# Two-layer transformer: how the queries and keys reach the contraction rows of the score matmuls

## The diff under test

The projections now give queries and keys with the head dimension on the partitions. In layer 0 a single matmul does so; in layer 1 the query and key are normalized with tokens on the partitions and then transposed. The three parts are made in that form in `levels`, once for a batch, and 48 transfers a batch on SyncE's queue copy each part into every contraction row that needs it, in `QT` and `KT`. The maxima alone are transposed in a step (`max_rows`, one transpose), copied by ScalarE and sent by two transfers into three rows of `QT`. `s1` and `s2` read `QT` and `KT` directly, over 48 and 64 rows. The lists of the small tasks move to other turns, and layer 0 prepares a batch one batch ahead instead of two.

```diff
-        QK = sb("QK", [P, 4, 2, 2, SEQ], BF16)
-        Q2 = sb("Q2", [P, 2, 2, SEQ], BF16)
+        levels = sb("levels", [P, 2, 3, SEQ], BF16)
+        mrows = sb("mrows", [P, 2, P], BF16)
+        SLOTS = ((0, 0, 0, 1, 1, 2), (0, 1, 2, 0, 1, 0))
+        FILLS = 16 * 2 * 2 * len(SLOTS[0])
...
+        @block.sync
+        def _(sp):
+            def step(g, r):
...
+                if within(n - 1, STEPS):
+                    own, q0 = ((r - 1) // 4) % 2, 2 * ((r - 1) % 4)
+                    sp.wait_ge(mt_used, n)
+                    for k in range(2):
+                        sp.dma_start(QT[64 * k + 48:64 * k + 51, own, q0:q0 + 2, :], mrows[24 * k:24 * k + 24, (r - 1) % 2, :])\
+                          .then_inc(m_placed, 16)
+                if qd >= 2 and within(b + 1, BATCHES):
+                    half = qd - 2
+                    sp.wait_ge(parts_ready, b + 2)
+                    for a, tile in ((1, KT), (0, QT)):
+                        for k in range(2):
+                            of = slice(64 * k + 32 * half, 64 * k + 32 * half + 32)
+                            for slot, level in enumerate(SLOTS[a]):
+                                to = slice(64 * k + 8 * slot, 64 * k + 8 * slot + 8)
+                                sp.dma_start(tile[to, 1 - par, 4 * half:4 * half + 4, :], levels[of, a, level, :])\
+                                  .then_inc(filled[half], 16)
...
-                    rows = slice(64 * (j % 2), 64 * (j % 2) + 64)
-                    if u % 8 == 0:
-                        pe.wait_ge(t1_used, 2 * n + 1 + u // 8)
+                    rows = slice(64 * (j % 2), 64 * (j % 2) + 48)
+                    if u == 0 and qd % 2 == 0:
+                        pe.wait_ge(filled[qd // 2], FILLS * (b + 1))
...
                     if u == 0:
-                        pe.wait_ge(t2_used, n - 1)
+                        pe.wait_ge(m_placed, 32 * (n - 1))
...
-                def t1(pair):
...
-                    for which in (1, 0):
-                        for t in range(TILES):
...
-                            mm = pe.transpose(turns(r, 3 * pair)[:, which, t * P:(t + 1) * P], hs, w["identb"][:, :])
...
-                def t2():
...
-                    for pair in range(2):
...
-                        for t in range(TILES):
...
-                            mm = pe.transpose(turns(r, 2)[:, pair, t * P:(t + 1) * P], hs, w["identb"][:, :])
...
+                def max_rows():
...
+                    pe.wait_ge(m_ready, n)
+                    pe.transpose(turned_max(r), mcols[:, :], w["identb"][:, :])\
+                      .then_inc(mt_made, 1)
...
+                def query_key(use, a):
...
+                    src, weights = xnT[:, (par + lead) % 2, :], w["wk" if a else "wq"]
+                    if causal:
+                        projected(use, src, weights).then_inc(qp_made, 1)
+                    else:
+                        pe.matmul(misc(r, use), weights[:, :], src, start=True, stop=True).then_inc(qp_made, 1)
...
+                    if qd == 0 and use in (0, 2) and causal and within(b + 1, BATCHES):
...
+                        turned(use, lambda t: qk[:, a, t * P:(t + 1) * P]).then_inc(n_made, 1)
...
-                        act.activation(Q2[:, (r - 1) % 2, :, :], turns(r, 2), ACT.Copy).then_inc(t2_used, 1)
+                        act.activation(mrows[0:48, (r - 1) % 2, :], turned_max(r)[0:48, :], ACT.Copy).then_inc(mt_used, 1)
...
-                        dve.tensor_copy(QK[:, (r + 1) % 4, pair, :, :], turns(r, 3 * pair)).then_inc(t1_used, 1)
...
+                    c.link(pool.tensor_copy(high, turnedT[:, :, :]))
+                    c.link(pool.tensor_tensor(rest[:, :, :], turnedT[:, :, :], high, ALU.subtract))
...
+                    c.link(pool.tensor_copy(mid, rest[:, :, :]))
+                    c.link(pool.tensor_tensor(low, rest[:, :, :], mid, ALU.subtract))
...
             dve.memset(kept["vv"][:, :, :, :, :], 0.0).then_inc(kept_zero, 1)
...
+            for k in (32, 96):
+                dve.memset(kept["QT"][k:k + 32, :, :, :].rearrange("p a q t -> p (a q t)"), 0.0)
+                dve.memset(kept["KT"][k:k + 32, :, :, :].rearrange("p a q t -> p (a q t)"), 1.0)
```

More of the change, by code:

```diff
@@ L35 @@
 STEPS = BATCHES * QUADS
-SLOT = 64
-MCOL = 48
 HIDDEN = 384
@@ L171, in centers, with setup @@
     assert c.n == CENTER_LINKS
-def setup(nc, x_dram, x, w, mats, ints, tri, kept, center, heads, deep):
+def setup(nc, x_dram, x, w, mats, ints, tri, kept, center, packed, heads, deep):
     with ExitStack() as ctx:
@@ L264, in _ @@
             dve.wait_ge(kept_zero, 1)
+            dve.memset(kept["mcols"][:, :], 0.0)
+            for k in (32, 96):
+                dve.memset(kept["QT"][k:k + 32, :, :, :].rearrange("p a q t -> p (a q t)"), 0.0)
+                dve.memset(kept["KT"][k:k + 32, :, :, :].rearrange("p a q t -> p (a q t)"), 1.0)
             ones = kept["vv"][:, :, :, :, :].rearrange("p a t (s o j) c -> p (a t s) o j c", s=2, o=2)
@@ L271, in _ @@
                 dve.wait_ge(turned, k + 1)
-                if k in heads:
+                if k in packed:
+                    to = dst.rearrange("p (k s e o j) -> p k s e o j", k=2, s=2, e=HD, o=2)
+                    of = ps[:, k % 2, 0:P].rearrange("p (s j k o e) -> p k s e o j", s=2, j=2, k=2, o=2)
+                    for m in range(4):
+                        last = dve.tensor_copy(to[:, m // 2, m % 2, :, :, :], of[:, m // 2, m % 2, :, :, :])
+                    last.then_inc(taken, 1)
+                elif k in heads:
                     to = dst.rearrange("p (s o j e) -> p s o j e", s=2, o=2, j=4)
@@ L311, in attention @@
         S1, S2, O, M = (0, 1, 2), (3, 4), 6, (5, 7)
[L313 to L321, removed]
+        QT, KT, vv, nought = kept["QT"], kept["KT"], kept["vv"], kept["nought"]
         xn = sb("xn", [P, TILES, DIM], F32)
         xnT = sb("xnT", [P, 2, SEQ], F32)
-        qk = sb("qk", [P, 2, 2, SEQ], F32)
+        turnedT = sb("turnedT", [P, 2, SEQ], F32)
         rest = sb("rest", [P, 2, SEQ], F32)
-        QK = sb("QK", [P, 4, 2, 2, SEQ], BF16)
-        Q2 = sb("Q2", [P, 2, 2, SEQ], BF16)
+        levels = sb("levels", [P, 2, 3, SEQ], BF16)
         PT = sb("PT", [P, 2, TILES, 4, SEQ], F32)
         OT = sb("OT", [P, SEQ], F32)
-        nmax = sb("nmax", [P, 2, TILES, 4], F32)
-        nrest = sb("nrest", [P, TILES, 4], F32)
+        nmax = sb("nmax", [P, 2, 2, 2 * TILES], F32)
+        nrest = sb("nrest", [P, 2, 2 * TILES], F32)
+        mcols = kept["mcols"]
+        mparts = mcols[:, 0:48].rearrange("p (k l c) -> p k l c", k=2, l=3)
+        mrows = sb("mrows", [P, 2, P], BF16)
         rec = sb("rec", [P, TILES * 4, 2], F32)
         ao = sb("ao", [P, 2, TILES, DIM], F32)
+        spare = sb("spare", [P, TILES], F32)
         if causal:
+            qk = sb("qk", [P, 2, SEQ], F32)
+            squares = sb("squares", [P, 2, SEQ], F32)
             gvar = sb("gvar", [P, 2 * TILES * HEADS], F32)
@@ L344, in attention @@
         v_made, v_used = sem("v_made"), sem("v_used")
-        parts_ready = sem("parts_ready")
-        t1_made, t1_used = sem("t1_made"), sem("t1_used")
-        t2_made, t2_used = sem("t2_made"), sem("t2_used")
+        parts_ready, split_chain = sem("parts_ready"), sem("split_chain")
+        filled = [sem(f"filled{s}") for s in range(2)]
         s1_made, s1_used = sem("s1_made"), sem("s1_used")
         s2_made, exp_done = sem("s2_made"), sem("exp_done")
-        m_ready, xn_chain = sem("m_ready"), sem("xn_chain")
+        m_chain, m_ready = sem("m_chain"), sem("m_ready")
+        mt_made, mt_used, m_placed = sem("mt_made"), sem("mt_used"), sem("m_placed")
         av_done, ot_ready = sem("av_done"), sem("ot_ready")
@@ L353, in attention @@
         x_added = sem("x_added")
-        m_chain, split_chain = sem("m_chain"), sem("split_chain")
         if causal:
-            head_chain, pool_chain = sem("head_chain"), sem("pool_chain")
+            head_chain = sem("head_chain")
             squared, rstd_ready, qk_ready = sem("squared"), sem("rstd_ready"), sem("qk_ready")
+            n_made, n_used = sem("n_made"), sem("n_used")
             g_made, g_used = sem("g_made"), sem("g_used")
         HEAD_LINKS = 2 + RSQRT_LINKS
-        M_LINKS, SPLIT_LINKS, POOL_LINKS = 3, 3, 2
+        M_LINKS, SPLIT_LINKS = 3, 4
+        SLOTS = ((0, 0, 0, 1, 1, 2), (0, 1, 2, 0, 1, 0))
+        FILLS = 16 * 2 * 2 * len(SLOTS[0])
         def run(eng, step):
-            for n in range(-9, 16):
+            for n in range(-4 * lead, 8 * 2):
                 step(n // 8, n % 8)
@@ L369, in run @@
                     step(g, r)
-            for n in range(STEPS - 8, STEPS + 6):
+            for n in range(STEPS - 8, STEPS + (8 if causal else 4)):
                 step(n // 8, n % 8)
@@ L377, in first, with ring, freed @@
             return P * i if causal else 0
[L379 to L387, removed]
+        def ring(bank, u):
```

(171 more changed lines are left out.)

191 lines of the change are left out of this document (43 added, 148 removed).

## The program it belongs to

```python
def _L0_attn_ref(x, Wq, Wk, Wv):
    q = (x @ Wq.T).reshape(B, S, H, Hd)                       # k, v alike
    energy = jnp.einsum('bqhd,bkhd->bhqk', q, k)
    attn = jax.nn.softmax(energy / jnp.sqrt(jnp.float32(D)), axis=-1)
    return jnp.einsum('bhqk,bkhd->bqhd', attn, v).reshape(B, S, D)

def _L1_attn_ref(x, mask, Wq, Wk, Wv, gq, bq, gk, bk, Wo, bo):
    q = (x @ Wq.T).reshape(N, L, H, D).transpose(0, 2, 1, 3)  # k, v alike
    q, k = _layernorm(q, gq, bq), _layernorm(k, gk, bk)       # over the 8 numbers of a head
    scores = jnp.einsum('nhld,nhmd->nhlm', q, k)
    scores = jnp.where(causal, scores, NEG)
    attn = jax.nn.softmax(scores, axis=-1)
    return jnp.einsum('nhlm,nhmd->nhld', attn, v).transpose(0, 2, 1, 3).reshape(N, L, EMB) @ Wo.T + bo

x = x + _L0_attn_ref(_layernorm(x), ...)
x = x + _L0_ffn_ref(_layernorm(x), ...)
x = x + _L1_attn_ref(_layernorm(x), ...)
x = x + _L1_ffn_ref(x, ...)                                   # 8 experts, 2 loops
```

## The kernel as it stood

| | |
|---|---|
| median of 3 runs | 3077.34 us (3073.01 to 3078.91) |
| profiled execution: time, span | 3073.82 us, 3072.1 us |
| busy in the span: TensorE, VectorE, ScalarE, GpSimd | 2403.1, 2069.3, 1624.4, 1179.7 us |
| of 500 to 1100 us (most of it layer 0): TensorE, VectorE, ScalarE, GpSimd | 528.9, 463.4, 381.0, 127.1 us |
| of 1500 to 1700 us (layer 1): TensorE, VectorE, ScalarE, GpSimd | 174.9, 140.7, 119.9, 83.1 us |
| first and last maximum of the two attention layers begin at | 61.5 and 2070.5 us |
| mean granted TensorE clock, 500 to 1100 and 1500 to 1700 us | 0.97 and 0.98 |

### Its profile

How to read it: one execution, slowest core, us unless ns; L and a number is a source line. 1 busy time by engine, 2 the same in 40 slices (tenths; PEclk the granted TensorE clock), 3 DMA queues, 4 the chain that set the end, 5 groups by cost and what they waited for, 6 DMA issues and landing times. The chain is left out here.

```text
span 3072.1 us, 67241 instructions
## 1 busy us (share of the span) xinstructions
PE 2403.1 (78%) x20480; PEld 1290.9 (42%) x20481; DVE 2069.3 (67%) x5659; ACT 1624.4 (53%) x3484; POOL 1179.7 (38%) x1570
## 2 busy tenths in 40 slices
PE   4999988988997985999898898994179596886940
PEld 2333333333332553555555555552156364554620
DVE  5888877877885774777677677764667465564422
ACT  0677777767776221666565565662046354453520
POOL 4323323323320005353443443412524576675534
PEclk8899999999999996999999999996589798898975
DMA  2000000000000000000000000001122232332421
GB/s 70 1 1 1 1 2 2 1 2 2 1 1 1 0 0 1 2 2 2 3 2 3 3 2 3 2 2 54 40 79 89 77 108 87 98 107 83 125 65 53
DMA packets 128476, 90.37 MB, mean 29 GB/s; under 512 B 19472, under 2 KB 119952, under 8 KB 128144
## 3 DMA queue, kind: packets, MB, share of 16 engines
q0 software_dynamic: 16384, 33.59, 3.6%
q1 hardware_dynamic: 60960, 29.38, 3.4%
q10 hardware_dynamic: 50800, 23.17, 2.6%
HBM read 44.13 MB, written 41.94 MB: 28 GB/s over the span
## 5 line engine op out<-in xcount | busy, mean ns | idle before, releaser
L650 DVE TENSOR_REDUCE l_nmax<-l_ps 128x1 f32<-128x512 f32 (+3 forms) x2048 | 1128.0, 585 | 396.8 <-PE l_ps L448 233.7
L592 ACT ACTIVATE l_PT<-l_ps 128x512 f32<-128x512 f32 (+3 forms) x2048 | 1008.4, 519 | 565.1 <-PE l_ps L467 327.3
L457 PE MATMUL l_ps<-l_Q,l_QK 64*128 64x512 bf16 (+3 forms) x2048 | 662.7, 349 | 72.2 <-ACT l_PT L592 63.7
L438 PE MATMUL l_ps<-l_QK 64*128 64x512 bf16 (+3 forms) x2048 | 604.8, 352 | 118.5 <-DVE l_nmax L650 89.6
L478 PE MATMUL l_ps<-l_PT,vv 128*32 128x512 f32 (+3 forms) x4096 | 470.4, 533 | 1.7 <-ACT l_PT L592 1.1
L737 POOL TENSOR_TENSOR parts<-l_nmax,nought 128x16 bf16<-128x16 f32 x128 | 33.9, 265 | 1041.9 <-DVE l_nmax L650 1041.9
L438 PEld LDWEIGHTS l_ps<-l_QK 64*128 64x128 bf16 x2048 | 173.4, 94 | 592.4 <-DVE l_nmax L650 465.0
L1115 PE MATMUL moe_ps<-moe_w,moe_xinT 128*128 x576 | 314.6, 630 | 0.1
L1291 POOL DMA_INDIRECT rows_in<-moe_rows,moe_scat_idx x256 | 251.3, 982 | 82.8 <-issue 82.5
L1278 POOL DMA_INDIRECT moe_yg<-rows_out,moe_gat_idx x256 | 246.0, 961 | 83.4 <-issue 82.5
L1332 DVE TENSOR_TENSOR moe_h<-moe_ps,moe_sg 128x256 f32<-128x256 f32 x288 | 121.9, 423 | 224.6 <-ACT moe_sg L1194 154.9
(11 more groups left out here) (250 smaller groups left out, 3838.7 us busy)
## 6 DMA issues: line engine op xcount, KB each, us to landing
moe_xin<-rows_in SPq DMA_DIRECT2D x288, 64.0 KB
rows_out<-moe_y ACTq DMA_DIRECT2D x288, 64.0 KB
x<-in_L_attn_x_dram SPq DMA_DIRECT2D x8, 512.0 KB, 7.2
rows_in<-moe_rows,moe_scat_idx POOLq DMA_INDIRECT x256
moe_yg<-rows_out,moe_gat_idx POOLq DMA_INDIRECT x256
out_dram<-x ACTq DMA_DIRECT2D x8, 512.0 KB, 3.4
moe_w<-in_L_ffn_w_dram SPq DMA_DIRECT2D x2, 1024.0 KB, 6.8
rows_in<-moe_nought SPq DMA_DIRECT2D x32, 64.0 KB, 1.6
```

The lines of the kernel that those rows point to most:

```text
L438: mm = pe.matmul(ps[:, S1[ring(u)], 0:width(i)], QK[rows, r % 4, j // 2, 0, i * P:(i + 1) * P], QK[rows, r % 4, j // 2, 1, 0:width(i)], st ...
L457: mm = pe.matmul(ps[:, S2[u % 2], first(i):SEQ], QK[rows, (r - 2) % 4, j // 2, 1, i * P:(i + 1) * P], Q2[rows, r % 2, j // 2, first(i):SEQ ...
L592: act.activation(PT[:, r % 2, i, j, first(i):SEQ], ps[:, S2[u % 2], first(i):SEQ], ACT.Exp, scale=scale).then_inc(exp_done, 1)
L650: dve.tensor_reduce(nmax[:, r % 2, i, j:j + 1], ps[:, S1[ring(u)], 0:width(i)], X_AXIS, ALU.max, negate=True).then_inc(s1_used, 1)
```

## A guess before measuring

TensorE was taken to set the step in both attention layers. From 3077 us, 159 us (three quarters of 212) came off and 10 us of setup went on, giving 2928 us; it predicted 2925 us, between 2850 and 3040 us.

## Measured

Run time went up by 7.5%.

The kernel after takes 3308.13 us (median of 8 runs, 3299.86 to 3311.73), the kernel before in the same runs 3076.89 us: a ratio of 1.0752, interval 1.0738 to 1.0765. The change makes it 231 us slower.

| us | before | after | difference |
|---|---|---|---|
| start to the first maximum of layer 0 | 61.5 | 94.3 | +32.8 |
| layer 0, first to last maximum | 895.2 | 997.4 | +102.2 |
| between the layers | 240.2 | 249.7 | +9.5 |
| layer 1, first to last maximum | 873.6 | 958.7 | +85.1 |
| from there to the end | 1001.6 | 1001.4 | -0.2 |

The account below looks back on a forecast made before the run.

Parts of the forecast that it names:

- What bounds the step: Both attention layers: TensorE sets the step, busy 529 of 600 us in layer 0; VectorE second, about 12 of 14.5 us.
- The gain: Attention layers: 24 transposes fewer a step save TensorE 117 us in layer 0 and 95 us in layer 1, 212 us together.
- the cut to three quarters: Both layers: score matmuls also wait for VectorE and ScalarE in places, so 159 of 212 us is counted.
- The queue: SyncE's queue: 24 fills at 0.8 us delay maxima 19 us; 10 us stalls in 32 batches, about 3250 us; slower 0.18.
- The setup: Before the first step: four more fills and a chain of transfers for the first batch, guessed at 10 us.

## Review

### Why the prediction was wrong

The forecast was 2925 us, between 2850 and 3040 us, and faster; the kernel took 3308 us.

**The main cause.** SyncE issues the transfers one after another, one every 0.72 us, the same for the new transfers of 6 and of 32 KB: two of 6 KB for the maxima take 1.5 us, twelve of 32 KB take 8.6 us. A batch sends 24 in a row (a train) twice, 17 us each time, where an unhindered step takes some 12 us. The first train is late for the batch's first matmul, and the second holds up the maxima queued behind it: in nearly every batch after a layer's first TensorE waits twice, some 6 us each time in layer 0, some 3 us for the first train and 7 to 8 us for the maxima in layer 1, and matmuls at half clock go with the waits. With two thirds of the trains' transfers left out, 8 in a row, the kernel took 2887 us, 421 us less; with the second train alone cut in two and the maxima let in between, all transfers kept, it took 3060 us, 248 us less.

**What bounds the step (held).** TensorE was named as the engine that sets the step. With as few transposes and the trains at 8 transfers, where TensorE waits for no transfer, a step of layer 0 took 12.2 us against 14.0 us before (the prediction had 14.5 us).

**The gain (held in size, in part by luck).** It was put at 117 us in layer 0 and 95 us in layer 1, if all of it passes to the end, and then cut to three quarters. With the queue relieved to 8 transfers in a row, layer 0 took 777.9 us and layer 1 775.5 us, against 895.2 and 873.6 us before: 117.3 and 98.1 us. So as much as the full sum came out, and the cut to three quarters was not needed, but the sum had counted TensorE's busy time alone, and that fell by only 91.5 and 62.0 us; the other 26 and 36 us are idle time of TensorE that went too, for which the sum had no term. The agreement to a few us is luck. That kernel leaves out two thirds of the transfers into the rows, so it shows the gain without the queue, and not what the whole change could reach.

**The queue (the step that failed).** It stood in the prediction only as the strongest way to the other side: a transfer every 0.8 us, 24 of them holding the maxima up for 19 us, a stall of 10 us in each of 32 batches, 3250 us. The mechanism was right (one every 0.72 us, 17 us for 24), but it was given a chance of 0.18. That its 3250 us lies near the measured 3308 us is partly luck: the gain was some 56 us larger than it took, and the stalls 83 us and the setup 23 us dearer. It saw one wait in a batch where there were two, and no lower clock. What failed is that the sum behind the forecast charged no time, beyond the first batch's, for 56 transfers a batch, though 56 times the 0.8 us of that same sentence is 45 us of issuing in a batch of 58 us, with two trains each longer than a step. That product should have been set against the deadlines of the two consumers before the chances were given. The trace of the kernel before had issues to read too: plain loads of 64 KB on the same queue, 0.40 to 0.44 us each, one every 0.47 us. By these the 24 would have taken some 11 us, less than a step, so these rows did not settle it; they called for a wide range. Measured against the kernel with 8 in a row, the two layers lost 13.7 us a batch (997.4 - 777.9, over 16) and 11.5 us (958.7 - 775.5, over 16), not 10.

**What the waits cost beyond themselves.** Around a wait the granted clock falls from 1.00 to 0.50 (0.63 and 0.74 in the mean of 13 us with such a wait), and a score matmul is recorded at 0.60 instead of 0.39 us. Of the 403 us that the two layers lost against the kernel with 8 transfers in a row, 277 us are idle time of TensorE and 126 us are the same instructions being busy for longer. That the lower clock is a consequence and not the cause is shown by the kernel with the short trains: as few transposes, and 0.98 granted in layer 0.

**The setup (a term too small).** A guess of 10 us; the first step started 32.8 us later. The four new fills of constants on VectorE take 3.47 + 6.88 us twice, 20.7 us, ahead of the weights, and VectorE's statistics of the input began 19.9 us later (40.85 against 20.99 us). Most of the rest comes with the first batch's 24 transfers, which are issued from 74.8 to 92.0 us, ahead of the first score matmul at 93.7 us: with 8 in that train the first maximum came 11.4 us sooner. With the four fills moved from VectorE to GpSimd, and nothing else changed, the first step started 12.0 us sooner, and the kernel took 3291.5 us.

The Trainium skill's page "DMA: Bandwidth & Descriptors" says under "Issuing engines are not separate DMA queues" that starting transfers on several engines saves only the initiating time, which is "usually small relative to the DMA itself". Here it is not small: the matmul that needs a train's last transfer started 2.0 us after the train's issue ended (586.6 to 588.6 us), one transfer holds the queue for 0.72 us, and issuing the first batch's train took 17.2 us. The trace disagrees, and the measurement decides: had the issuing been small, the time would have come out near that of the kernel with short trains, 2887 us.

What stays open: why one of the new transfers goes every 0.72 us and a plain load every 0.47 us is not shown. Two other remedies were not tried: the maxima on another engine's queue, and an earlier start of the first train, which in layer 0 begins right when GpSimd has made the three parts (568.8 us), 14 us before its consumer is ready (582.8 us).

### What to carry to other kernels

Where work moves from a compute engine to many small transfers, multiply their number by the issue time of one, and compare the length of each train with the time until its first consumer; bytes and bandwidth (26 GB/s in layer 0 here) do not show it. In a queue that runs in order, a transfer that every step waits for should not stand behind a train that is needed only steps later: letting it in between was worth 248 us here with the same transfers. And constants that are written once still cost time if the engine that writes them has the first step's work behind them: moving 20.7 us of fills to an idle engine gave 12.0 us back.

### What the runs showed of the hardware

The issue of a transfer on SyncE's queue did not follow the bytes: transfers of 6 KB and of 32 KB, both into other partitions of the on-chip memory, went one every 0.72 to 0.77 us (mostly 0.66 to 0.71 us each, and the gap to the next). Plain loads of 64 KB took 0.42 us, and mostly 0.61 to 0.76 us once ScalarE's queue had begun to issue its broadcasts of 0.1 KB at some 0.68 us each; in the kernel before, where ScalarE's queue issued seven transfers of 0.43 to 0.45 us and no such broadcasts, the same loads stayed at 0.43 us. That the two queues slow each other is not shown by more than this. Two rows of the kernel after (start, duration), and one of the kernel before:

```profile
1.73 0.42 SPq L196 DMA_DIRECT2D raw<-in_L_attn_Wv_dram  x1
...
4.28 0.69 SPq L198 DMA_DIRECT2D rawi<-in_L_ffn_w_gate_dram  x1
```

```profile
5.52 0.43 SPq L200 DMA_DIRECT2D rawi<-in_L_ffn_w_gate_dram  x1
```

A VectorE fill of the same bytes took 3.47 us as 4096 words and 6.88 us as 8192 bfloat16, on 32 partitions. The Trainium skill's page "VectorE: DVE Perf Modes" has this under "Zero memsets can be issued as uint32 (trn2)": the time goes by elements and not by bytes; the trace agrees.

VectorE's scaling of 1152 integers on each partition took 0.74 us alone and 7.57 us beside GpSimd's fills. The page "SBUF — State Buffer" of the Trainium skill says under "Who interferes with whom" that some VectorE instructions, `tensor_scalar` among them, can take the pair of ports that VectorE shares with GpSimd, if their operands allow it, and that whoever issues first has the pair for its whole instruction while the other is blocked. The rows agree with VectorE being the one blocked: by its record the scaling began at 12.48 us, before the first of GpSimd's two fills ended (12.57 us), and ended 0.6 us after the second (20.05 against 19.44 us).
